# Reciprocal deviations of all layer norms by GpSimd powers in place of VectorE Newton steps

## The chip, the cores and the metric

One core of a Trainium2 chip. Times are device microseconds of one execution. The kernel is a whole decoder layer in one launch: attention, a state space mixer and a mixture of experts, each followed by a layer norm.

## What is computed

```python
x = _layernorm(x + attn(x))            # 16 heads of 128, rms-normed q and k, tanh softcap, causal
x = _layernorm(x + ssm(ctx, z=x))      # scan of 16 states over 256 channels, gated by silu(x)
x = _layernorm(x + ffn(x))             # 8 experts, the best 2 weighted, silu(h0) * h1

def _layernorm(x, axis=-1, eps=1e-05):
    m = jnp.mean(x, axis=axis, keepdims=True)
    v = jnp.var(x, axis=axis, keepdims=True)
    return (x - m) / jnp.sqrt(v + eps)
```

x is 4 x 256 x 256 float32, so there are 4 batches (b or u below) and three norms for each, 12 in all. A norm handles the 256 rows of a batch as 2 tiles of 128 partitions; the deviation of one norm is a tile of 128 x 2.

## The kernel before

The program writes out the order of every engine by hand and ties the engines with counting semaphores. Attention runs in 4 groups of 4 heads; a group has 4 units, one per batch, and unit U also projects k, q and v of the next units. The first three groups are a loop (to about 318 us), the last is written out with `ending=True`. In each unit the four heads go through `scores` (PE), `softcap` and `exps` (ACT), `mask` (POOL), `values` (PE), `invert_z` and `norm_o` (DVE), then the turned o is split by ACT (`copy_turned`) and DVE (`low_o`) and projected (`project_out`), and DVE adds the result to y_acc (`add_y`). Beside it each unit runs four of the 16 scan states (j = 0 to 3): `spread` (PE), `scan_in`, `scan`, `scan_out` (DVE), `decay` (ACT), `sum_y` (POOL). POOL also makes the factors of the rms norms: `norm_factors` is a `tensor_tensor` with ALU.pow of 128 x 16 sums against a tile `mhalf` full of -0.5, and `scale_q` uses it; `low_x2` and `low_expert` make the low parts of split float32 operands.

The norms lie in the last group and behind it. `make_x1(b)` is the norm after attention, `make_x2(b)` adds the gated mixer output and is the norm after it, and x3 is the last. All three use `layer_norm` (L961), a Python generator whose pieces, ended by `yield`, are dealt out between other DVE work: `beside(early)` (L1110) issues one piece of each stream it is given, `run(g, n)` n pieces, `mix` one piece of each in turn until all have ended. In unit u of the last group `early` is x2[u-2] and x1[u-1], `late` (3 pieces at the unit's end) is x2[u-1]; in unit 3 five pieces of x1[3] go into the end of the unit, the rest is mixed with x2[2] and the first expert's `make_steps` behind it. The pieces of a norm are: statistics of both tiles (L967), aggregates (L972), lx = variance + eps (L978), then eleven steps of `chain_steps` (the integer guess L853 and L854, then three rounds of L857, L858, L859, each waiting on a semaphore for the one before), and the normalizing pair (L983), which subtracts the mean and multiplies by the reciprocal deviation `ln_r`.

What follows a norm: x1[b] goes to ACT's `gate(b)` (silu), then POOL's `gate_y(b)` and PE's `turn_gated(b)`; x2[b] goes to PE's `turn_x2(b)`, ACT's `copy_x2(b)` and POOL's `low_x2(b)`, and from there to the router and the experts (`hidden`, `down`); x3[b] to the store of batch b by the SP queue. The experts run from about 423 us; their last sums (L1244) are followed by the four norms x3.

Of the kernel before, what the change touches and what calls it, by code (L numbers as in the profile page):

```python
# [12 lines left out]
ALU = mybir.AluOpType  # L13
# [3 lines left out]
I32 = mybir.dt.int32  # L17
ds = bass.ds

P = 128  # L20
B, T, D = 4, 256, 256
N = B * T
NT = T // P
# [10 lines left out]
RMS_EPS, LN_EPS = 1e-6, 1e-5  # L34
SCORE_SCALE = DH ** 0.5 / CAP
MAGIC = float(0x5F3759DF)
HI, LO = 0, 1
# [6 lines left out]
K_TURN, O_TURN, Q_TURN, Y_TURN, TURNS, EVACS, FIRST = 0, 2, 4, 6, 7, 6, 4  # L44
NEWTON = 3
CHAIN = 3 + 3 * NEWTON


def build(nc, xT, x, wkqv, woT, qw, kw, cosT, sinT, ctxT, in_projT, channels, x_projT,
          dt_projT, gate, experts, out):  # L50
    with ExitStack() as ctx:
        def sb(name, shape, dt=F32):
            return ctx.enter_context(nc.sbuf_tensor(name, shape, dt))
# [60 lines left out]
        lx = sb("lx", [P, B * NT])  # L114
        lt = sb("lt", [P, B * NT])
        gl = sb("gl", [P, B * NT, E])
# [683 lines left out]
        def _(dve):  # L800
# [46 lines left out]

            def chain_steps(x, y, t, first, final, s, at):

                steps = [first]
                steps.append(lambda: dve.tensor_scalar(t.bitcast(I32), x.bitcast(I32), 1, None, ALU.logical_shift_right))  # L853
                steps.append(lambda: dve.tensor_scalar(y.bitcast(I32), t.bitcast(I32), -1.0, MAGIC, ALU.mult, ALU.add))  # L854
                for k in range(NEWTON):
                    dst = final if k == NEWTON - 1 else y
                    steps.append(lambda: dve.tensor_tensor(t, y, y, ALU.mult))  # L857
                    steps.append(lambda: dve.scalar_tensor_tensor(out=t, in0=t, scalar=-0.5, in1=x, op0=ALU.mult, op1=ALU.mult))  # L858
                    steps.append(lambda dst=dst: dve.scalar_tensor_tensor(out=dst, in0=t, scalar=1.5, in1=y, op0=ALU.add, op1=ALU.mult))  # L859
                for n, make in enumerate(steps):  # L860
                    if n:
                        dve.wait_ge(s, at + n)
                    make().then_inc(s, 1)
                    yield

            def run(steps, n=CHAIN):
                for _ in range(n):
                    next(steps, None)
# [92 lines left out]
            def layer_norm(buf, b, s_step, at, s_done):  # L961
# [13 lines left out]

                def first():
                    dve.wait_ge(s_step, at + 2)
                    return dve.tensor_scalar(lx[:, n], mv[:, n, 1], LN_EPS, None, ALU.add)  # L978
                yield from chain_steps(lx[:, n], ln_r[:, n], lt[:, n], first, ln_r[:, n], s_step, at + 2)
                dve.wait_ge(s_step, at + 2 + CHAIN)  # L980
                for t in range(NT):
# [341 lines left out]
        def _(pool):  # L1323
# [66 lines left out]


            def gate_y(b):
                at = slice(b * T, (b + 1) * T)
                pool.wait_ge(s_gate, b + 1)
                pool.wait_ge(s_ysum, ((GROUPS - 1) * B + b) * 4 + 6)
                pool.tensor_tensor(gated[:, :, at], y_m[:, :, at], gate_in[:, :, at], ALU.mult).then_inc(s_gt, 1)
# [11 lines left out]
            def unit(i, u, more, splits, ending=False):  # L1408
                U = i * B + u
                mask(U, 0)  # L1410
                mask(U, 1)
                if splits and u == B - 1:
                    split_low(i + 1, V)
# [23 lines left out]
                if ending and u in (1, 2):  # L1437
                    gate_y(u - 1)
                if ending and u == 3:
                    low_x2(1)  # L1440
                sum_y(U, u, 3)
# [4 lines left out]
            for u in range(B):  # L1446
                unit(GROUPS - 1, u, u < B - 1, False, True)
            low_expert(1, 1)
            low_x2(2)
            with pool.Fori(1, E // 2) as i:  # L1450
                for p in range(2):
                    low_expert(i * 2 + p, p)


# [43 lines left out]
```

## Time and profile before

| | us |
|---|---|
| median of 3 runs | 579.91 (576.85 to 581.8) |
| profiled execution | 579.8 |
| its span | 578.1 |
| PE busy | 506.1 (88%) |
| DVE busy | 459.3 (79%) |
| ACT busy | 359.9 (62%) |
| POOL busy | 313.5 (54%) |

PE is TensorE, DVE VectorE, ACT ScalarE, POOL GpSimd. Lines such as L857 are lines of the kernel before. The granted clock of PE is a share of its full speed.

### The profile page before, as it was taken

To read this page: it belongs to the slowest core of one execution; us is meant where nothing else is said; L and a number is where in the kernel's file an instruction comes from. 1 tells how busy PE (TensorE), PEld (TensorE's weight loads), DVE (VectorE), ACT (ScalarE), POOL (GpSimd) and SP (SyncE) were. 2 spreads that over 40 slices of the span, in tenths; PEclk is the share of its full clock that TensorE was granted. 3 is DMA by queue.
4 is the path that set the end of the run, shared out by engine and by line. 5 is a ranking of instruction groups with operands and counts; after the bars stand their busy time and mean duration, and the time that the engine had idled before them with its cause. 6 is when DMAs were issued, how large, how long until landed. Compare 5 with 4: busy or idle time off the path is not lost.

```text
span 578.1 us, 9334 instructions
## 1 busy us (share of the span) xinstructions
PE 506.1 (88%) x2992; PEld 433.5 (75%) x2992; DVE 459.3 (79%) x907; ACT 359.9 (62%) x794; POOL 313.5 (54%) x224
## 2 busy tenths in 40 slices
PE   3768999898999898999898997966578999999992
PEld 1446888687898687888787886865467988888881
DVE  2959879888888897888897899899999756555658
ACT  3896888777888777878776879675224432232220
POOL 2645975986876976966976866454550120122200
PEclk9897999999999999999999999878599999999997
DMA  9100220000030000040003000000110011110002
GB/s 282 63 1 1 75 72 2 1 1 2 32 113 0 0 0 0 0 145 0 0 2 106 0 2 1 1 2 1 56 41 15 1 56 54 56 54 0 0 1 73
DMA packets 16235, 18.96 MB, mean 33 GB/s; under 512 B 2248, under 2 KB 12624, under 8 KB 16208
## 3 DMA queue, kind: packets, MB, share of 16 engines
q1 hardware_dynamic: 15104, 16.00, 8.6%
q10 hardware_dynamic: 1104, 2.62, 1.2%
q8 instruction: 14, 0.23, 0.1%
q14 instruction: 13, 0.11, 0.1%
HBM read 17.57 MB, written 1.05 MB: 32 GB/s over the span
## 4 chain that ended last, share of the span: by engine, by line
PE 37%; issue 18%; DVE 17%; POOL 17%; ACT 7%; DMA 1%; POOLq 0%; DVEq 0%; SPq 0%; ACTq 0%
PE bank L243 10%; PE bank L245 9%; PE bank L244 9%; POOL y_m L1361 7%; POOL whl L1365 3%; POOL qk L1347 3%; POOL pT L1352 2%; DVE hb L943 2%; POOL rs L1339 2%; PE bank L300 2%; PE bank L316 2%; PE bank L327 1%; ACT kT L652 1%; DVE hb L937 1%; DVE bn L967 1%
## 5 line engine op out<-in xcount | busy, mean ns | idle before, releaser
L1361 POOL TENSOR_TENSOR y_m<-y_m,hb 128x512 f32<-128x512 f32 x64 | 91.9, 1436 | 75.0 <-DVE hb L948 75.0
L943 DVE TENSOR_TENSOR_SCAN hb<-dA,hb 128x512 f32<-128x512 f32 x64 | 98.0, 1531 | 2.0
L243 PE MATMUL bank<-whl,xhl 128*128 128x512 f32 x192 | 84.5, 440 | 8.1 <-POOL whl L1365 7.4
L245 PE MATMUL bank<-whl,xhl 128*128 128x512 f32 x192 | 77.2, 402 | 0.0
L244 PE MATMUL bank<-whl,xhl 128*128 128x512 f32 x192 | 76.6, 399 | 0.0
L1406 POOL TENSOR_TENSOR whl<-wraw,whl 128x1536 fp32r<-128x1536 f32 x8 | 28.0, 3497 | 84.0 <-DVE whl L1068 84.0
L1352 POOL TENSOR_TENSOR pT<-pT,causal 128x256 f32<-128x256 f32 x64 | 55.9, 878 | 18.9 <-ACT pT L664 18.9
L672 ACT ACTIVATE dA<-delta,a_cur 128x255 f32<-128x255 f32 x128 | 59.4, 531 | 5.9 <-DVE a_cur L927 2.9
L766 ACT ACTIVATE dA<-bank 128x512 f32<-128x512 f32 x32 | 19.1, 598 | 67.8 <-PE bank L245 67.8
L1339 POOL TENSOR_TENSOR rs<-ss,mhalf 128x16 f32<-128x16 f32 x16 | 50.7, 3168 | 16.8 <-DVE ss L846 16.8
L1231 DVE TENSOR_TENSOR qk<-dA,bank 128x512 f32<-128x512 f32 x32 | 22.0, 687 | 44.0 <-PE bank L245 44.0
L243 PE MATMUL bank<-xhl,whl 128*128 128x512 f32 (+1 forms) x136 | 51.7, 380 | 2.9 <-POOL xhl L1402 1.8
L244 PE MATMUL bank<-xhl,whl 128*128 128x512 f32 (+1 forms) x136 | 51.4, 378 | 0.0
L245 PE MATMUL bank<-xhl,whl 128*128 128x512 f32 (+1 forms) x136 | 51.3, 377 | 0.0
L846 DVE TENSOR_REDUCE ss<-squares 128x4 f32<-128x516 f32 x64 | 43.6, 682 | 8.4 <-ACT squares L554 8.3
L243 PEld LDWEIGHTS bank<-whl,xhl 128*128 128x128 f32 x192 | 37.0, 193 | 15.2 <-issue 9.3
L554 ACT ACTIVATE squares<-bank 128x512 f32<-128x512 f32 x64 | 38.1, 595 | 14.1 <-PE bank L245 12.8
L300 PE MATMUL bank<-ident,qk 128*128 128x128 f32 x256 | 37.9, 288 | 9.7 <-DVE oT L920 5.5
L657 ACT ACTIVATE pT<-bank,rs 128x256 f32<-128x256 f32 x64 | 30.0, 469 | 24.0 <-PE bank L317 24.0
L937 DVE TENSOR_TENSOR hb<-du,bank 128x512 f32<-128x512 f32 x64 | 43.6, 681 | 1.8 <-PE bank L339 1.8
L948 DVE TENSOR_TENSOR hb<-hb,bank 128x512 f32<-128x512 f32 x64 | 43.4, 678 | 0.8
L300 PEld LDWEIGHTS bank<-ident,qk 128*128 128x128 f32 x256 | 29.4, 146 | 18.5 <-issue 8.9
(170 smaller groups left out, 1484.4 us busy)
## 6 DMA issues: line engine op xcount, KB each, us to landing
wraw<-in_experts SPq DMA_DIRECT2D x8, 768.0 KB, 4.8
wraw<-in_wkqv SPq DMA_DIRECT2D x9, 512.0 KB, 6.6
wo_raw<-in_woT SPq DMA_DIRECT2D x4, 512.0 KB, 3.4
wraw<-in_wkqv ACTq DMA_DIRECT2D x3, 512.0 KB, 8.5
y_acc<-in_x SPq DMA_DIRECT2D x1, 1024.0 KB, 8.3
out<-xn SPq DMA_DIRECT2D x4, 256.0 KB, 2.2
o_s<-in_xT ACTq DMA_DIRECT2D x1, 512.0 KB, 4.1
qT<-in_xT ACTq DMA_DIRECT2D x1, 512.0 KB, 5.8
```

The costliest lines, as they stand in the source:

```text
L243: pe.matmul(dst, s[HI], m[HI], start=n == 0, stop=False)
L244: pe.matmul(dst, s[HI], m[LO], start=False, stop=False)
L245: last = pe.matmul(dst, s[LO], m[HI], start=False, stop=n == len(pairs) - 1)
L300: last = pe.transpose(turn[n % 2][:, h * P:(h + 1) * P], src[:, h * DH:(h + 1) * DH], ident[:, :])
L672: last = act.activation(dA[:, j % 2, c, 1:T], delta[:, c, u * T + 1:(u + 1) * T], ACT.Exp, scale=a_cur[:, c, j:j + 1])
L846: dve.tensor_reduce(ss[:, par, x_, :], squares[:, x_ % 2], mybir.AxisListType.X, ALU.add).then_inc(s_squared, 1)
L937: dve.tensor_tensor(hb[:, j % 2], du[:, :, u * T:(u + 1) * T], bx(bc_bank[:, 0:T]), ALU.mult).then_inc(s_dbu, 1)
L943: dve.tensor_tensor_scan(h, dA[:, j % 2].rearrange("p c t -> p (c t)"), h, 0.0, ALU.mult, ALU.add).then_inc(s_scan, 1)
L948: dve.tensor_tensor(hb[:, j % 2], hb[:, j % 2], bx(bc_bank[:, T:2 * T]), ALU.mult).then_inc(s_bcfree, 1)
L1339: pool.tensor_tensor(rs[:, par], ss[:, par], mhalf[:, :, :], ALU.pow).then_inc(s_stat, 1)
L1352: pool.tensor_tensor(d, d, bcast(causal[:, :].rearrange("p (o t) -> p o t", o=1), [P, 2, P]), ALU.mult).then_inc(s_masked, 1)
L1361: pool.tensor_tensor(y, y, hb[:, j % 2], ALU.add).then_inc(s_ysum, 1)
```

## The change

The eleven steps of `chain_steps` go away for all 12 norms. DVE makes lx as before; POOL then raises it to -0.5 by one `tensor_tensor` with ALU.pow of 128 x 2 (`deviations`), and DVE's normalizing pair waits for that. The generator keeps two empty pieces between lx and the normalizing pair, where twelve pieces stood with L853 to L859, so the pair comes nine pieces sooner in the order of DVE. On POOL the powers stand: behind mask(U, 1) of units 1 to 3 for x1[u-1] and of units 2 and 3 for x2[u-2]; in unit 3 ahead of `low_x2(1)` for x1[3]; behind the last unit ahead of `low_expert(1, 1)` for x2[2], behind `low_x2(2)` for x2[3]; at the very end for x3[0] to x3[3].

```diff
-            def chain_steps(x, y, t, first, final, s, at):
-                steps = [first]
-                steps.append(lambda: dve.tensor_scalar(t.bitcast(I32), x.bitcast(I32), 1, None, ALU.logical_shift_right))
-                steps.append(lambda: dve.tensor_scalar(y.bitcast(I32), t.bitcast(I32), -1.0, MAGIC, ALU.mult, ALU.add))
-                for k in range(NEWTON):
-                    dst = final if k == NEWTON - 1 else y
-                    steps.append(lambda: dve.tensor_tensor(t, y, y, ALU.mult))
-                    steps.append(lambda: dve.scalar_tensor_tensor(out=t, in0=t, scalar=-0.5, in1=x, op0=ALU.mult, op1=ALU.mult))
-                    steps.append(lambda dst=dst: dve.scalar_tensor_tensor(out=dst, in0=t, scalar=1.5, in1=y, op0=ALU.add, op1=ALU.mult))
...
@@ layer_norm
-                def first():
-                    dve.wait_ge(s_step, at + 2)
-                    return dve.tensor_scalar(lx[:, n], mv[:, n, 1], LN_EPS, None, ALU.add)
-                yield from chain_steps(lx[:, n], ln_r[:, n], lt[:, n], first, ln_r[:, n], s_step, at + 2)
-                dve.wait_ge(s_step, at + 2 + CHAIN)
+                dve.wait_ge(s_step, at + 2)
+                dve.tensor_scalar(lx[:, n], mv[:, n, 1], LN_EPS, None, ALU.add).then_inc(s_step, 1)
+                yield
+                yield
+                yield
+                dve.wait_ge(s_step, at + 4)
@@ gpsimd
+            def deviations(b, s_step, at):
+                n = slice(NT * b, NT * (b + 1))
+                pool.wait_ge(s_step, at + 3)
+                pool.tensor_tensor(ln_r[:, n], lx[:, n], mhalf[:, 0, 0:NT], ALU.pow).then_inc(s_step, 1)
@@ unit (gpsimd)
                 mask(U, 0)
                 mask(U, 1)
+                if ending and u >= 2:
+                    deviations(u - 2, s_b[u - 2], 1)
+                if ending and u >= 1:
+                    deviations(u - 1, s_a[u - 1], 0)
...
                 if ending and u == 3:
+                    deviations(3, s_a[3], 0)
                     low_x2(1)
                 sum_y(U, u, 3)
@@ behind the units
+            deviations(2, s_b[2], 1)
             low_expert(1, 1)
             low_x2(2)
+            deviations(3, s_b[3], 1)
             with pool.Fori(1, E // 2) as i:
                 for p in range(2):
                     low_expert(i * 2 + p, p)
+            for b in range(B):
+                deviations(b, s_c[b], 0)
```

## Rows read from the trace of the kernel before

**Rows 1.** Stretches: us, busy time (instructions) of each engine, granted PE clock, DMA.

```profile
core 0: us, PE busy (x) PEld busy (x) DVE busy (x) ACT busy (x) POOL busy (x), PEclk, DMA share, GB/s
340.40:367.00 26.60, 23.17 (x138) 20.10 (x138) 24.93 (x51) 20.68 (x46) 14.90 (x13) 0.94 0.00 1
367.00:393.20 26.20, 21.12 (x130) 18.77 (x129) 24.07 (x63) 19.68 (x44) 14.61 (x12) 0.87 0.00 1
393.20:421.00 27.80, 16.80 (x81) 14.76 (x80) 25.38 (x55) 10.45 (x23) 13.16 (x10) 0.63 0.09 29
...
447.00:566.30 119.30, 118.50 (x711) 105.91 (x712) 71.96 (x153) 37.75 (x62) 21.04 (x6) 1.00 0.08 27
```

**Rows 2.** Groups by line and form, DVE: count, busy us, mean ns, idle before.

```profile
L857 DVE TENSOR_TENSOR lt<-ln_r 128x2 f32<-128x2 f32 x36 | 9.7, 288 | 0.0
```

**Rows 3.** Timeline (start, us, engine, line, tiles), DVE and POOL, unit 3.

```profile
405.11 2.66 DVE L983 TENSOR_SCALAR xn<-xn,mv,ln_r 128x256 f32<-128x256 f32 x2
407.69 3.37 DVE L858 SCALAR_TENSOR_TENSOR lt<-lt,lx 128x2 f32<-128x2 f32 x1
...
407.59 3.46 POOL L1406 TENSOR_TENSOR whl<-wraw,whl 128x1536 fp32r<-128x1536 f32 x1
```

**Rows 4.** Groups by line and form, POOL.

```profile
L1339 POOL TENSOR_TENSOR rs<-ss,mhalf 128x16 f32<-128x16 f32 x16 | 50.7, 3168 | 16.8 <-DVE ss L846 16.8
...
L1406 POOL TENSOR_TENSOR whl<-wraw,whl 128x1536 fp32r<-128x1536 f32 x8 | 28.0, 3497 | 84.0 <-DVE whl L1068 84.0
...
L1372 POOL TENSOR_TENSOR xhl<-qT,xhl 128x512 fp32r<-128x512 f32 x2 | 2.6, 1276 | 0.0
```

**Rows 5.** Timeline, POOL and DVE, unit 1: a scan inside a power.

```profile
346.85 2.91 POOL L1339 TENSOR_TENSOR rs<-ss,mhalf 128x16 f32<-128x16 f32 x1 [0.69 <-DVE ss L846]
...
348.25 1.23 DVE L943 TENSOR_TENSOR_SCAN hb<-dA,hb 128x512 f32<-128x512 f32 x1
```

**Rows 6.** Timeline, ACT and DVE, unit 1.

```profile
355.50 1.06 ACT L646 ACTIVATE oT<-bank 128x512 fp32r<-128x512 f32 x2
...
356.49 1.26 DVE L920 TENSOR_TENSOR oT<-bank,oT 128x512 fp32r<-128x512 f32 x2
```

**Rows 7.** Timeline, PE, ACT and POOL, unit 2 (idle time before, and its releaser).

```profile
373.12 0.46 PE L327 MATMUL bank<-v_s,pT 128*128 128x129 f32 x2 [0.58 <-DVE o_s L958]
...
381.81 1.58 PE L300 MATMUL bank<-ident,o_s 128*128 128x128 f32 x8 [2.57 <-DVE o_s L958]
...
382.88 1.15 ACT L646 ACTIVATE oT<-bank 128x512 fp32r<-128x512 f32 x2
...
371.27 1.28 POOL L1361 TENSOR_TENSOR y_m<-y_m,hb 128x512 f32<-128x512 f32 x1 [0.82 <-DVE hb L948]
...
374.00 2.91 POOL L1339 TENSOR_TENSOR rs<-ss,mhalf 128x16 f32<-128x16 f32 x1 [0.76 <-DVE ss L846]
```

**Rows 8.** Timeline, PE and DVE, unit 3.

```profile
405.41 0.64 PE L329 MATMUL bank<-v_s,pT 128*128 128x129 f32 x2
...
411.66 1.97 PE L300 MATMUL bank<-ident,o_s 128*128 128x128 f32 x8 [5.18 <-DVE o_s L958]
...
420.27 0.69 DVE L1103 TENSOR_TENSOR y_acc<-y_acc,bank 128x512 f32<-128x512 f32 x1 [0.91 <-PE bank L245]
```

**Rows 9.** Timeline, POOL, DVE and PE, the step into the experts.

```profile
421.87 1.26 POOL L1402 TENSOR_TENSOR xhl<-u_s,xhl 128x512 fp32r<-128x512 f32 x1 [1.15 <-ACT xhl L688]
...
422.52 0.63 DVE L978 TENSOR_SCALAR lx<-mv 128x2 f32<-128x2 f32 x1
...
431.66 0.47 PE L243 MATMUL bank<-xhl,whl 128*128 128x512 f32 x1 [1.07 <-DVE qk L1231]
...
435.68 0.66 PE L374 MATMUL bank<-ident,xn 128*128 128x128 f32 x4 [1.00 <-DVE xn L983]
...
446.10 0.66 PE L374 MATMUL bank<-ident,xn 128*128 128x128 f32 x4 [0.65 <-DVE xn L983]
```

**Rows 10.** Timeline, DVE, the last 12 us.

```profile
566.26 1.65 DVE L1244 SCALAR_TENSOR_TENSOR xn<-bank,cwt,xn 128x256 f32<-128x256 f32 x4
...
574.00 1.38 DVE L983 TENSOR_SCALAR xn<-xn,mv,ln_r 128x256 f32<-128x256 f32 x4
```

More of the change, by code:

```diff
@@ L35 @@
 SCORE_SCALE = DH ** 0.5 / CAP
-MAGIC = float(0x5F3759DF)
 HI, LO = 0, 1
@@ L44 @@
 K_TURN, O_TURN, Q_TURN, Y_TURN, TURNS, EVACS, FIRST = 0, 2, 4, 6, 7, 6, 4
-NEWTON = 3
-CHAIN = 3 + 3 * NEWTON
 def build(nc, xT, x, wkqv, woT, qw, kw, cosT, sinT, ctxT, in_projT, channels, x_projT,
@@ L114, in build @@
         lx = sb("lx", [P, B * NT])
-        lt = sb("lt", [P, B * NT])
         gl = sb("gl", [P, B * NT, E])
@@ L846, in squares_of, with run @@
                 dve.tensor_reduce(ss[:, par, x_, :], squares[:, x_ % 2], mybir.AxisListType.X, ALU.add).then_inc(s_squared, 1)
-            def chain_steps(x, y, t, first, final, s, at):
-                steps = [first]
-                steps.append(lambda: dve.tensor_scalar(t.bitcast(I32), x.bitcast(I32), 1, None, ALU.logical_shift_right))
-                steps.append(lambda: dve.tensor_scalar(y.bitcast(I32), t.bitcast(I32), -1.0, MAGIC, ALU.mult, ALU.add))
-                for k in range(NEWTON):
-                    dst = final if k == NEWTON - 1 else y
-                    steps.append(lambda: dve.tensor_tensor(t, y, y, ALU.mult))
-                    steps.append(lambda: dve.scalar_tensor_tensor(out=t, in0=t, scalar=-0.5, in1=x, op0=ALU.mult, op1=ALU.mult))
-                    steps.append(lambda dst=dst: dve.scalar_tensor_tensor(out=dst, in0=t, scalar=1.5, in1=y, op0=ALU.add, op1=ALU.mult))
[L860 to L866, printed above, removed]
+            def run(steps, n):
                 for _ in range(n):
```

## The prediction

> **What bounds the kernel now.** I read the page first, then the table of stretches, the groups by line, and the timelines of DVE, POOL, PE and ACT from 318 us on. All that the diff touches lies in the last group of heads, in the step from it into the experts (421 to 447 us) and in the last 12 us; before 318 us nothing is changed, and I give it 0. The stretches [rows 1] are units 1, 2 and 3 of the last group, and the experts. PE is busy 23.2 of 26.6, 21.1 of 26.2, then 16.8 of 27.8 us, at granted clocks of 0.94, 0.87 and 0.63; DVE is busy over 90% of each. In these units DVE sets the pace more and more, and PE waits. From 447 to 566.3 PE is busy 118.5 of 119.3 us and no norm runs: nothing to gain. After that only DVE works.
>
> **What is removed.** Eleven DVE instructions on 2 columns for each of 12 norms, 132 in all: 9 Newton steps and 2 of the integer guess. The first of the three Newton lines holds 9.7 us in 36 instructions [rows 2]. The mean is 0.29 us although most take 0.15: a few took over 3. The timeline shows where these stood: the Newton step begun at 407.69 took 3.37 us and ended with POOL's 3.46 us subtraction begun at 407.59. The normalizing pair ahead of it took 2.66 us beside POOL's work [rows 3], where four of them in the tail take 1.38 [rows 10]. So a DVE instruction with both inputs in SBUF, or of the normalizing kind, can stand still until POOL's instruction ends. That is the larger part of what the change can take off the path; the arithmetic itself is 0.07 to 0.15 us a step.
>
> **What is added.** Twelve POOL powers on 2 columns, each between lx and the normalizing. The trace has only the power of norm_factors, on 16 columns: 2.91 us undisturbed [rows 5], 3.17 in the mean [rows 4]. That is the upper bound (columns cost nothing). POOL's subtractions of 512 and 1536 columns take 1.276 and 3.497 us [rows 4], that is 2.17 ns a column and 0.17 us fixed; the fixed part is the lower bound. With it a power costs (2.91 - 0.17) / 16 = 0.17 us a column, so two columns cost 0.51. I take 0.5, since the subtractions grow with their columns and a power does more for each. The hand-over back to DVE I put at 0.1 us. A power does not seem to hold DVE up: within the one from 346.85 to 349.76 a scan, with two SBUF inputs, took 1.23 us [rows 5], as undisturbed ones do.
>
> The Trainium skill (GPSIMD Engine Reference, section 4.1 Engine selection) speaks against such a move: elementwise work on two inputs belongs on VectorE, GpSimd being about twice as slow. Taken at its word a power would be 0.3 us (an estimate, twice the 0.15 of a DVE step), and the sum, with two powers in a row at the end, about 0.4 us better than mine. The 128x16 power of 2.91 us [rows 5] disagrees: this operation is far dearer on GpSimd than twice. What the rule leaves out is that one power replaces eleven instructions.
>
> **The sum**, by stage; each shift is against the stage's own old times:
>
> - *Unit 1* carries x1[0]. Its eleven steps cover some 4 us of DVE, but ACT is full here: it copies oT until 355.50 + 1.06 = 356.56, after a table load and the gate's silu, and DVE's second subtraction low_o ended at 357.75 [rows 6]. Without the steps it follows the copy directly: 356.6 + 0.7 = 357.3. **-0.4**; the rest of the 4 us becomes waiting.
> - *Unit 2* carries x2[0] and x1[1]. PE waited 0.58 us for norm_o(0) and 2.57 us for norm_o(3) at 381.81 [rows 7]. Free of the steps norm_o(3) can come 2.7 us earlier, soon after PE's last values. ACT is the cover again: its oT copies from 382.88 stand behind the gate's table load and move only some 0.7 us, and low_o then follows them more closely by 0.5: **-1.2** on scan_out(2), on POOL's sum_y and gate_y behind it and on PE's turn. The two powers (1.0 us) stand on POOL ahead of sum_y(0), mask(2) and norm_factors, and POOL idled 0.82 us ahead of that sum_y and 0.76 ahead of norm_factors [rows 7]: they are hidden. Without that idle time, mask(3), the values of head 3 and norm_o(3) would all be late by up to 1.0.
> - *Unit 3* carries x2[1] and x1[2], with nothing left to fill PE. The heads go in turn (PE values, DVE norm_o); the last values ended at 405.41 + 0.64 = 406.05, but DVE stood in the two stalls of [rows 3], and norm_o(3) released PE only at 411.66, after 5.18 us idle [rows 8]. Without the stalls: 406.05 + 0.6 for the reciprocal and norm_o = 406.7, so 5.0 earlier. The two normalizing pairs now stand between heads 0 and 1, and expert_high(0, 1) with them; they meet mask and sum_y on POOL, and I take 0.4 back. Turns, copies, projection and the sum in y_acc at 420.27 move along: **-4.6**.
> - *421 to 447.* Here POOL's order costs. The power of x1[3] stands ahead of low_x2(1), which began at 421.87 and on which PE's first expert waited. Now POOL first waits for lx (last ended 422.52 + 0.63 = 423.15, free of its own stall 422.67), then the power, then the scan that has started: some 1.9 us late. But PE waited further on anyway, 1.07 us for make_h and 1.00 for x2[2] at 435.68 [rows 9]; both go. The power of x2[2] ends just as low_expert(1, 1) follows on POOL, and I let DVE's normalizing lose that race and stand for that subtraction's 3.4 us, with make_h behind it. Left over at PE's second half of hidden(1): **-0.6**. The wait of 0.65 for x2[3] at 446.10 [rows 9] goes too: **-0.7**, with 0.1 behind it.
> - *Tail.* The last rows are summed 566.26 to 567.91, then statistics to 569.2. x3[0] and x3[1] are normalized next (1.37; their powers were done by 567.2), then aggregates and lx of x3[2] and x3[3] to 570.9, two powers (1.0), two hand-overs (0.2), the last pair (0.7): 572.8, where it was 575.38 [rows 10]. **-2.6**; the stores follow as before.
>
> Sum: 0.4 + 1.2 + 4.6 + 0.6 + 0.7 + 2.6 = 10.1. The profiled execution took 579.8 (span 578.1 and 1.7 around it), against a median of 579.91: 579.8 - 10.1 = **569.7**.
>
> **Rivals.**
>
> 1. *The power is slow; slower than before.* At 2.91 us each POOL becomes the bound. Unit 1: 2.9 less 0.69 idle ahead of norm_factors [rows 5] less 0.3 of reserve = +1.9. Unit 2: 5.8 less 1.6 idle less the 2.7 won on norm_o(3) = +1.5. Unit 3: the powers delay norm_o(1) and all behind it by 1.6 more, -3.0. The step: low_x2(1) 4.3 late less PE's waits of 2.1 = +2.2. Tail: powers of x3[1] end at 572, those of x3[2] and x3[3] at 579: +4.4. Together +7.0: 586.8. On the line between 0.5 and 2.91 it decides from 1.9 us a power. Against it stands the growth by column [rows 4]. Chance 0.09.
> 2. *The standing still moves to the normalizing pairs.* They come early now, beside POOL's masks and sum_y. If each loses, units 1 and 2 give 0, unit 3 2.6 (a sum_y of 1.3 and a mask of 0.7 lost), the step 0, the tail 2.6: 574.6. For it: the pair of 2.66 us [rows 3]. Against it: DVE only stands still where POOL began first. Chance 0.20.
> 3. *A power holds DVE up for its whole length.* Eight of 0.5 us before 447 give back 4.0: 573.7. Against it: the scan of 1.23 us inside one [rows 5]. Chance 0.05. The Trainium skill (SBUF — State Buffer, section Who interferes with whom) would have it so: whoever issues first keeps the shared ports for the whole instruction. By that rule the time is this rival's; it fits [rows 3], but the scan's row disagrees with it for the power.
> 4. *The clock stays up in unit 3.* The granted clock was 0.63 there [rows 1], mostly the lower level of 1.2 GHz, and PE had idled between the heads. With PE less idle the projection would not take the 5 us that end in the sum at 420.27 but half of it, and turns and values 2 less: -14 in all, 565.5. Chance 0.08. The contrary, such a slow projection in unit 2, costs about 2 and lies in my range.
>
> **The numbers.** My sum has 0.58. About 1% is what a measurement of this kernel can tell from no change: faster is below 574.1, slower above 585.7. Faster: my sum, rival 4 and a third of rival 2, 0.72. Slower: rival 1, 0.09. The rest, 0.19, is within 1%. The range, 564 to 577, reaches from rival 4 over rivals 2 and 3 with the 2 us of a slow projection; rival 1 is left out above it.
>
> **What would show it.** Powers of 128x2 at 0.4 to 0.7 us on POOL. No 2-column DVE instruction beyond 1 us between 340 and 450. PE's idle time ahead of the first turn of o in unit 3 down from 5.18 to about 1. low_x2(1) starting behind a power and a scan. The end of DVE 5 us after the last row sum, not 7.5. I am wrong if POOL no longer idles ahead of norm_factors, if the normalizing pairs take 2 us or more in most units, or if PE's waits in the units stay while DVE has gaps.

## The result, and the profile after

The changed kernel takes 574.52 us in the median (573.58 to 575.02), the kernel before in the same comparison 580.16 (576.85 to 581.88). The ratio is 0.9898, with a 95% interval of 0.9876 to 0.9921: 1% faster. 569.7 was predicted, with a range of 564 to 577. The time is inside the range, and the direction is right, but only 5.6 us of 10.1 came. The prediction drew its line for "faster" at 574.1, and 574.52 lies just above it. The profiled execution took 573.77, its span is 571.7 (before 579.8 and 578.1).

From the page of the changed kernel, first the busy time of each engine, then the chain that ended last, by engine:

```profile
PE 506.7 (89%) x2992; PEld 434.9 (76%) x2992; DVE 439.0 (77%) x775; ACT 359.5 (63%) x794; POOL 323.3 (57%) x236
...
PE 42%; POOL 20%; issue 18%; DVE 9%; ACT 8%; DMA 1%; POOLq 0%; DVEq 0%; SPq 0%; ACTq 0%
```

DVE fell from 17% of the chain to 9%. The stretches of units 1, 2 and 3 and of the experts, with the columns of [rows 1]:

```profile
340.70:367.00 26.30, 23.04 (x139) 20.05 (x138) 21.45 (x40) 20.59 (x46) 15.56 (x14) 0.94 0.00 1
367.00:392.50 25.50, 21.28 (x129) 18.83 (x128) 20.38 (x40) 19.54 (x44) 15.98 (x14) 0.87 0.00 1
392.50:414.80 22.30, 14.80 (x82) 12.96 (x81) 18.28 (x32) 10.48 (x23) 14.71 (x12) 0.77 0.12 36
...
441.50:560.00 118.50, 117.70 (x689) 104.90 (x688) 69.14 (x138) 37.65 (x62) 21.05 (x6) 0.99 0.09 27
```

DVE has 3.5 us less work in unit 1 and 3.7 less in unit 2 (24.93 and 24.07 before), but the units became only 0.3 and 0.6 us shorter. Unit 3 lost 5.5 us.

Both traces, and those of the experiments, can be cut at the same instructions: the first scan_in of units 1, 2 and 3, the y sum of unit 3 (the add at 420.27 in [rows 8]), the first matmul of the experts, the second group of logits (PE L379, L383 before), PE's end; the tail runs from the last row sum to the end of DVE. Lengths in us; "start" is where unit 1 begins.

| kernel | start | unit 1 | unit 2 | unit 3 | to first expert | to logits | experts | tail |
|---|---|---|---|---|---|---|---|---|
| before | 340.50 | 26.51 | 26.17 | 27.09 | 2.92 | 29.47 | 113.97 | 9.12 |
| after | 340.82 | 26.20 | 25.52 | 21.55 | 5.35 | 27.32 | 115.96 | 6.96 |
| shift | +0.32 | -0.31 | -0.65 | -5.54 | +2.43 | -2.15 | +1.99 | -2.16 |
| predicted | 0 | -0.4 | -1.2 | -4.6 | -1.3, the two together | | 0 | -2.6 |
| x3_only | 340.40 | 26.55 | 26.44 | 27.13 | 2.92 | 29.57 | 113.97 | 6.96 |
| x12_only | 340.72 | 27.76 | 25.51 | 21.56 | 5.35 | 27.25 | 115.39 | 9.13 |
| low_x2_first | 340.65 | 27.25 | 25.79 | 21.71 | 2.92 | 29.57 | 114.45 | 6.96 |
| no_power | 340.81 | 27.23 | 28.00 | 22.83 | 2.92 | 28.89 | 114.45 | 6.23 |
| two_powers | 340.51 | 26.74 | 27.33 | 22.35 | 6.01 | 27.19 | 115.46 | 8.14 |
| pair_late | 341.09 | 27.09 | 24.49 | 22.24 | 5.35 | 27.91 | 114.44 | 6.03 |
| before_expert_later | 340.59 | 25.01 | 25.99 | 23.29 | 5.53 | 27.53 | 115.46 | 9.13 |
| x3_pair_late | 340.96 | 27.39 | 25.87 | 21.75 | 5.35 | 27.34 | 115.98 | 6.02 |
| expert_early | 340.95 | 27.32 | 25.84 | 21.74 | 2.91 | 29.13 | 114.45 | 6.96 |
| early_and_late | 340.72 | 27.28 | 25.81 | 21.72 | 2.91 | 29.13 | 114.46 | 6.02 |
| three_places | 340.57 | 26.24 | 26.77 | 19.79 | 2.94 | 29.15 | 114.45 | 6.03 |

The shifts of the after row add up to -6.1; the spans differ by 6.4.

The timeline of unit 3 (start, us, engine, line, tiles, idle time before and its releaser), DVE, then PE. It answers to [rows 3] and [rows 8]:

```profile
396.69 0.73 DVE L962 TENSOR_SCALAR xn<-xn,mv,ln_r 128x256 f32<-128x256 f32 x2 [0.35 <-POOL ln_r L1375]
397.34 0.42 DVE L936 TENSOR_TENSOR o_s<-bank,rz 128x256 f32<-128x256 f32 x1
397.67 1.71 DVE L1047 CAST whl<-wraw 128x1536 fp32r<-128x1536 f32 x1
399.38 1.46 DVE L962 TENSOR_SCALAR y_acc<-y_acc,mv,ln_r 128x256 f32<-128x256 f32 x2
...
401.32 0.46 PE L323 MATMUL bank<-v_s,pT 128*128 128x129 f32 x2 [2.51 <-DVE o_s L936]
...
406.04 1.97 PE L296 MATMUL bank<-ident,o_s 128*128 128x128 f32 x8 [0.29 <-DVE o_s L936]
```

PE now waits 0.29 us ahead of its turn of o, where it waited 5.18. Part of that wait has moved up: 2.51 us ahead of the values of head 2, because between two norm_o DVE stands in the cast (1.71 here; the same cast in three_places, at 397.76, takes 0.95) and in the normalizing pair of x1[2] (1.46, where an undisturbed pair takes 0.73).

The step into the experts, POOL, PE and DVE in order of time. It answers to [rows 9]:

```profile
416.59 1.55 POOL L1375 TENSOR_TENSOR ln_r<-lx,mhalf 128x2 f32<-128x2 f32 x1 [1.36 <-DVE lx L955]
418.13 1.26 POOL L1387 TENSOR_TENSOR xhl<-u_s,xhl 128x512 fp32r<-128x512 f32 x1
...
419.44 0.59 PE L239 MATMUL bank<-xhl,whl 128*128 128x512 f32 x1 [4.28 <-POOL xhl L1387]
...
421.94 3.49 POOL L1391 TENSOR_TENSOR whl<-wraw,whl 128x1536 fp32r<-128x1536 f32 x1
...
422.00 3.90 DVE L962 TENSOR_SCALAR xn<-xn,mv,ln_r 128x256 f32<-128x256 f32 x2 [0.82 <-POOL ln_r L1375]
```

low_x2(1) stands behind the power of x1[3], and that power took 1.55 us instead of 0.70: it began while a DVE scan was running (416.42 to 417.65) and ended 0.49 us behind it. PE waits 4.28 us where it waited 1.84. At 422.00 the pair of x2[2] stands still for the whole of low_expert, as foreseen. The granted clock (seventh figure) shows that PE was slow at that time. Stretches of the changed kernel, the first expert matmuls and the first after the second logits:

```profile
419.40:423.40 4.00, 3.96 (x10) 3.12 (x11) 3.14 (x8) 0.60 (x1) 3.37 (x3) 0.57 0.00 0
...
450.00:454.00 4.00, 4.00 (x22) 3.93 (x21) 2.58 (x16) 1.49 (x2) 0.00 (x0) 0.57 0.01 4
```

and the kernel before, over its own first expert matmuls:

```profile
423.00:427.00 4.00, 3.81 (x17) 3.19 (x18) 3.93 (x11) 0.60 (x1) 2.05 (x3) 1.00 0.00 0
```

PE ran its first nine matmuls mostly at the lower level (1.2 GHz): they begin 0.43 us apart instead of 0.23, and the tenth comes 3.75 us behind the first (2.16 before). Nothing that PE waits for later takes these 1.6 us up, so they are lost here. PE is still in this work when the pair ends at 425.90. And right after the second logits there is a second such period, which before and seven of the experiments do not have.

It is tempting to put the first period down to the 4.28 us of idling ahead of it. An experiment described below, x3_only, speaks against that: there PE idles 1.84 us, as before, and its first expert matmuls are just as slow.

```profile
423.44 0.63 PE L243 MATMUL bank<-xhl,whl 128*128 128x512 f32 x1 [1.84 <-POOL xhl L1416]
...
423.40:427.40 4.00, 3.96 (x10) 3.12 (x11) 3.93 (x11) 0.60 (x1) 2.06 (x2) 0.57 0.00 0
```

In x3_only the slowness costs nothing in the end: two later waits shrink from 1.07 and 1.00 us to 0 and 0.59, and the second logits come after 29.57 us (29.47 before).

The tail, DVE and POOL, to be held against [rows 10]:

```profile
562.12 1.65 DVE L1223 SCALAR_TENSOR_TENSOR xn<-bank,cwt,xn 128x256 f32<-128x256 f32 x4
...
566.56 0.29 DVE L955 TENSOR_SCALAR lx<-mv 128x2 f32<-128x2 f32 x2
566.80 1.51 POOL L1375 TENSOR_TENSOR ln_r<-lx,mhalf 128x2 f32<-128x2 f32 x2 [3.29 <-DVE lx L955]
567.53 1.55 DVE L962 TENSOR_SCALAR xn<-xn,mv,ln_r 128x256 f32<-128x256 f32 x4 [0.68 <-POOL ln_r L1375]
```

From the end of the row sums (563.77) to the end of DVE (569.08) it is 5.3 us; before it was 7.5.

### The profile page after: what moved, and what is told of

Its sections match the earlier page's. It is cut to its first block, busy times and chain, and to the rows that moved or that the text cites. A ratio compares the mean times of both kernels' runs of the same rounds, so it can differ in the third digit from the quotient of the medians.

```text
span 571.7 us, 9214 instructions
## 1 busy us (share of the span) xinstructions
PE 506.7 (89%) x2992; PEld 434.9 (76%) x2992; DVE 439.0 (77%) x775; ACT 359.5 (63%) x794; POOL 323.3 (57%) x236
## 4 chain that ended last, share of the span: by engine, by line
PE 42%; POOL 20%; issue 18%; DVE 9%; ACT 8%; DMA 1%; POOLq 0%; DVEq 0%; SPq 0%; ACTq 0%
PE bank L239 11%; PE bank L240 11%; PE bank L241 11%; POOL y_m L1340 8%; POOL pT L1331 3%; POOL whl L1344 3%; POOL qk L1326 3%; PE bank L296 2%; POOL rs L1318 2%; PE bank L312 2%; PE bank L323 1%; DVE hb L921 1%; ACT kT L648 1%; DVE hb L915 1%; DMA ctx_s<-in_ctxT 1%
## 5 line engine op out<-in xcount | busy, mean ns | idle before, releaser
L239 PE MATMUL bank<-xhl,whl 128*128 128x512 f32 (+1 forms) x136 | 52.4, 385 | 4.3 <-POOL xhl L1387 4.3
L240 PE MATMUL bank<-xhl,whl 128*128 128x512 f32 (+1 forms) x136 | 52.1, 383 | 0.0
L241 PE MATMUL bank<-xhl,whl 128*128 128x512 f32 (+1 forms) x136 | 51.9, 382 | 0.0
```

The costliest lines, as they stand in the source:

```text
L239: pe.matmul(dst, s[HI], m[HI], start=n == 0, stop=False)
L240: pe.matmul(dst, s[HI], m[LO], start=False, stop=False)
L241: last = pe.matmul(dst, s[LO], m[HI], start=False, stop=n == len(pairs) - 1)
```

## The experiments

The theory: the gain is the end of the standing still in unit 3 and the shorter chain of the tail; what is missing went to POOL's order ahead of the first expert, and to the pairs that stand beside POOL's work. Against it: the powers themselves cost (their length, or ports), or the lost part was never in these places. Ratios are to the kernel before, run beside each.

### Only the norms of the tail, only the others

x3_only keeps the Newton steps in x1 and x2, x12_only in x3:

```diff
+                if power:
+                    dve.tensor_scalar(lx[:, n], mv[:, n, 1], LN_EPS, None, ALU.add).then_inc(s_step, 1)
...
+                    dve.wait_ge(s_step, at + 4)
+                else:
...
+                    yield from chain_steps(lx[:, n], ln_r[:, n], lt[:, n], first, ln_r[:, n], s_step, at + 2)
```

> Powers in the four last norms (x3) alone, Newton steps kept in x1 and x2. Theory A (the gain is made of separate stages: the tail gives 2.2, the stalls of unit 3 give 5.5, the step into the experts gives some back): 2.2 us less than before, about 578, ratio 0.996; DVE's end 6.9 to 7.0 us after the start of the last row sum, where it was 9.1. Theory B (the tail is worth nothing by itself, the stores hide it): no change, ratio 1.000.

Measured: 577.47 (576.28 to 577.77), ratio 0.9962 (0.9938 to 0.9986). The lengths of all stages are those of before to 0.3 us, except the tail: 6.96 instead of 9.12. Theory A held.

> Powers in x1 and x2, Newton steps kept in x3: the complement. Theory A: 574.5 + 2.2 = 576.7, ratio 0.994, and the tail back at 9.1 us. Unit 3 from its first scan input to the sum in y_acc 21.5 us as in the changed kernel, against 27.1 before. Theory B: as the changed kernel, 574.5.

Measured: 576.64 (574.18 to 576.96), ratio 0.9935 (0.9911 to 0.9959). Units 2 and 3 and the step are those of after to 0.1 us, the tail is that of before. The two gains, 0.38% and 0.65% (each known to 0.24%), make 1.03%, and the whole change brings 1.02%: within these intervals the halves add up. Unit 1 is the exception: 27.76 at a granted clock of 0.88, with the same instructions that take 26.20 at 0.94 in after. More on that at no_power.

### What a power costs

Powers of 1, 2, 4, 8 and 16 columns at the start of POOL's program, and two multiplications for comparison:

```diff
+            for k, w in enumerate((1, 2, 4, 8, 16)):
+                pool.tensor_tensor(wc[:, k, 0:w], wa[:, 0:w], wb[:, 0:w], ALU.pow)
+            for k, w in enumerate((2, 16)):
+                pool.tensor_tensor(wc[:, 5 + k, 0:w], wa[:, 0:w], wb[:, 0:w], ALU.mult)
```

> The changed kernel, and at POOL's idle start powers of 1, 2, 4, 8 and 16 columns and multiplications of 2 and 16 columns, on spare tiles. Theory A (a fixed part and a part by column, from 0.70 us at 2 and 2.91 at 16): 0.39 + 0.158 a column, so 0.54, 0.70, 1.02, 1.65, 2.91. Theory B (steps of several columns): 1, 2 and perhaps 4 columns alike at 0.70. The multiplications 0.2 us for both. Time as the changed kernel.

The groups by line and form of this kernel's first 11 us, POOL (L1359 power, L1361 multiplication; count, busy us, mean ns):

```profile
L1359 POOL TENSOR_TENSOR wc<-wa,wb 128x16 f32<-128x16 f32 x1 | 2.9, 2899 | 0.0
...
L1359 POOL TENSOR_TENSOR wc<-wa,wb 128x2 f32<-128x2 f32 x1 | 0.7, 708 | 0.0
L1359 POOL TENSOR_TENSOR wc<-wa,wb 128x1 f32<-128x1 f32 x1 | 0.6, 556 | 0.1
...
L1361 POOL TENSOR_TENSOR wc<-wa,wb 128x16 f32<-128x16 f32 x1 | 0.2, 221 | 0.0
...
L1361 POOL TENSOR_TENSOR wc<-wa,wb 128x2 f32<-128x2 f32 x1 | 0.2, 195 | 0.0
```

(2899 - 556) / 15 = 156 ns a column and 400 ns fixed. The growth by column was right (0.17 taken). The fixed part was not: the 0.17 us of the subtractions is that of a simple operation (the multiplications here have 0.19), a power has twice that. So 0.70 a power, not 0.5. The kernel's one execution took 575.09 us, as after.

### Two powers in place of one

```diff
+                pool.tensor_tensor(lt[:, n], lx[:, n], mhalf[:, 0, 0:NT], ALU.pow)
                 pool.tensor_tensor(ln_r[:, n], lx[:, n], mhalf[:, 0, 0:NT], ALU.pow).then_inc(s_step, 1)
```

> The changed kernel with each power issued twice (once into a spare tile), 24 in all at 0.70 us. Theory A: hidden in units 1 and 2 (at most 0.3 to 0.6 each, since POOL had 0.0 idle left ahead of norm_factors but ACT sets the pace), 0.7 in unit 3, 0.7 in the step, 1.4 in the tail: 574.5 + 3.2 = 577.7. Theory B (POOL has become the bound of the units): 8 powers of 0.7 in the last group and 1.4 in the tail, +7: 581.5.

Measured: 578.25 (577.69 to 579.41), ratio 0.9973 (0.9953 to 0.9993), 0.75% or some 4 us above after. By stage against after: unit 1 +0.5, unit 2 +1.8, unit 3 +0.8, first expert +0.7, tail +1.2. So the length of a power does lie on the path once it is 0.7 longer, and at 1.4 us a power three quarters of the gain are gone. (How the 4 us divide among the units is less sure; see no_power.) It doesn't show that the first 0.7 cost as much, since POOL's idle time is used up first: in after POOL no longer idles ahead of the norm_factors of unit 2, which starts at 373.80, where it started at 374.00 after 0.76 idle [rows 7].

### No power at all

The twelve powers are left out, and DVE copies lx to ln_r in their place, so the root is missing from the result:

```diff
+                dve.wait_ge(s_step, at + 3)
+                dve.tensor_scalar(ln_r[:, n], lx[:, n], 1.0, None, ALU.mult).then_inc(s_step, 1)
...
-                    deviations(3, s_a[3], 0)
```

> The changed kernel without any power: DVE makes the factor by one multiplication of lx by 1, so the normalizing multiplies by the variance plus eps and not by its root's reciprocal; the root is left out. It shows what the powers and the waits for POOL cost in all. Theory A: the step gains 2.4 (low_x2(1) starts at once), the tail 1.4 to 1.8 (two powers and two hand-overs), unit 3 about 0.5 (0.35 wait for the power, less standing still of the cast and pairs), units 1 and 2 nothing: 574.5 - 4.5 = 570. Theory B (the powers are hidden everywhere but in the tail): 572.7.

Measured: 574.93 (572.89 to 575.93), ratio 0.9907 (0.9876 to 0.9939). Neither theory held: without any powers it is no faster than after. The table shows where the time went in the profiled execution. The places that the theory names did get better: first expert 2.92 instead of 5.35, tail 6.23 instead of 6.96. But unit 2 grew by 2.5 us and unit 3 by 1.3. A stretch of unit 2 that holds most of its projection, in no_power:

```profile
390.00:396.00 6.00, 6.00 (x35) 5.95 (x35) 3.81 (x8) 1.51 (x4) 1.30 (x1) 0.68 0.00 0
```

and the corresponding one in the kernel before:

```profile
388.00:393.20 5.20, 4.68 (x37) 4.55 (x37) 4.59 (x9) 2.84 (x6) 1.82 (x2) 0.90 0.00 0
```

35 matmuls in 6.0 us of PE at a granted clock of 0.68, against 37 in 4.7 at 0.90; the y sum of this unit waited 1.92 us for PE (0.30 before). The work is the same; the period at the lower level fell onto PE's densest part instead of onto its waits. Pairs also stood still that do not in after: 1.59 us in unit 2, 2.16 in unit 3 (at 400.31), and in the step the pair of x1[3], 3.71 (at 425.19).

Whether the edit itself brought the low period there is not shown. The period moves without any edit to a unit's work: unit 1, with the same instructions, has 26.51 us at a granted clock of 0.94 in before and 25.01 at 1.00 in before_expert_later. The four executions of no_power run from 572.89 us, at a mean granted clock of 0.966, to 575.93 at 0.950, and the profiled one (575.35, 0.950) is one of the slow ones. Differences of 1 to 2 us in one unit of one profile are therefore no verdict on an edit, and this run sets no price on the powers by itself: leaving them out also moved the pairs.

### The wait ahead of the first expert

low_x2(1) ahead of the power of x1[3]:

```diff
-                    deviations(3, s_a[3], 0)
                     low_x2(1)
+                    deviations(3, s_a[3], 0)
```

> The changed kernel with low_x2(1) ahead of the power of x1[3] on POOL. Theory A (PE's first expert waits for low_x2(1), which waits for lx, the scan and the power): PE's wait of 4.28 us falls to about 2.0, the experts start 2.2 to 2.4 us earlier, and nothing behind takes it back, since PE is busy without a gap from there: 572.3. Theory B (the next wait, for x2[2] or make_h, takes it back): less than 0.7 us gained.

Measured: 574.13 (573.38 to 574.48), ratio 0.9904 (0.9882 to 0.9925): the same as after. Its timeline, PE and DVE:

```profile
418.32 0.50 PE L239 MATMUL bank<-xhl,whl 128*128 128x512 f32 x1 [1.84 <-POOL xhl L1387]
...
423.32 3.85 DVE L962 TENSOR_SCALAR xn<-xn,mv,ln_r 128x256 f32<-128x256 f32 x2 [0.82 <-POOL ln_r L1375]
...
427.92 0.68 PE L239 MATMUL bank<-xhl,whl 128*128 128x512 f32 x1 [2.17 <-DVE qk L1210]
```

PE starts 2.43 us sooner after the y sum, again after 1.84 idle, and at full clock. It then arrives at its next half before DVE has got out of the pair and made h, and waits 2.17: to logits it takes 29.57 where after takes 27.32. Nearly all is given back: theory B. Nor is the low period of the clock avoided. It follows this second wait:

```profile
427.90:431.90 4.00, 3.98 (x11) 3.14 (x12) 3.59 (x12) 2.25 (x4) 0.00 (x0) 0.57 0.62 197
```

The stand of 3.90 us in after costs nothing only because PE is late itself. One thing is kept: the stretch behind the second logits has a granted clock of 1.00, and the experts take 114.45 instead of 115.96.

So low_expert(1, 1) was put ahead of the two powers as well, to let DVE's pairs come after it. Against the changed kernel:

```diff
+                    low_x2(1)
+                    low_expert(1, 1)
                     deviations(3, s_a[3], 0)
-                    low_x2(1)
+                    deviations(2, s_b[2], 1)
...
-            deviations(2, s_b[2], 1)
-            low_expert(1, 1)
             low_x2(2)
```

> The changed kernel with POOL's order low_x2(1), low_expert(1, 1), power of x1[3], power of x2[2], sum_y(3). Theory A (low_x2_first gained nothing because the pair of x2[2] stood 3.85 us behind low_expert(1, 1) and PE then waited 2.17 us for make_h; with low_expert begun ahead of the powers the pair stands still for nothing): PE's first expert starts 2.4 us earlier and the wait for make_h is under 0.3: 572.2. Theory B (another wait takes it, the low part of expert 1 or the gate of the last batch): 574.

Measured: 572.67 (571.79 to 574.08), ratio 0.9879 (0.9833 to 0.9925). The timeline, POOL, DVE and PE:

```profile
418.67 4.50 POOL L1391 TENSOR_TENSOR whl<-wraw,whl 128x1536 fp32r<-128x1536 f32 x1
...
423.87 0.74 DVE L962 TENSOR_SCALAR y_acc<-y_acc,mv,ln_r 128x256 f32<-128x256 f32 x2 [1.62 <-POOL ln_r L1375]
...
425.49 1.67 DVE L962 TENSOR_SCALAR xn<-xn,mv,ln_r 128x256 f32<-128x256 f32 x2 [0.81 <-POOL ln_r L1375]
...
427.90 0.47 PE L239 MATMUL bank<-xhl,whl 128*128 128x512 f32 x1 [1.72 <-DVE qk L1210]
```

The stand of 3.85 is gone, but low_expert began beside a scan and took 4.50 itself, and DVE then waited 1.62 and 0.81 for the powers. PE's wait went from 2.17 to 1.72 and not to almost nothing. The median is 1.8 us below that of after; the profile shows 0.6 in the step (32.04 from y sum to logits, 32.67 in after) and 1.5 in the clock of the experts, and 1.6 more in the units than in after, so that its span, 571.3, is 0.4 below. Its four executions (571.79 to 574.08) overlap those of after (573.58 to 575.02), and so do the intervals of the ratios. That it is faster than after is likely and not shown; still less do these runs tell how much would be the order and how much the clock.

### Where the pairs stand

Nine more empty turns of DVE's round between lx and the pair, in all norms:

```diff
-                yield
-                yield
-                yield
+                for _ in range(12):
+                    yield
```

> The changed kernel with nine more empty pieces, so that the normalizing pair stands in DVE's order where it stood before, behind norm_o(3) or close ahead of it. Theory A (the earlier place matters: late, the pairs of unit 3 meet sum_y(1), low_x2(0) and low_expert(0, 0) on POOL again, 2.7 us and more): unit 3 takes 2 to 5 us longer than the changed kernel's 21.5, in all 576.5 to 579. Theory B (only the Newton steps stood still in a way that mattered): within 0.7 us of 574.5.

(Eleven pieces stood between lx and the pair before, and two in the changed kernel; hence nine.)

Measured: 572.67 (571.5 to 573.11), ratio 0.987 (0.9833 to 0.9907). Both theories expected a longer time. All four executions are below the nine of after, though the intervals of the ratios overlap. Unit 3 is 0.7 us longer, though, and the timeline shows that the pairs fared worse, and what came of it, DVE and PE:

```profile
401.79 1.68 DVE L961 TENSOR_SCALAR xn<-xn,mv,ln_r 128x256 f32<-128x256 f32 x2
...
403.93 4.25 DVE L961 TENSOR_SCALAR y_acc<-y_acc,mv,ln_r 128x256 f32<-128x256 f32 x2
...
404.07 1.97 PE L296 MATMUL bank<-ident,o_s 128*128 128x128 f32 x8 [0.59 <-DVE o_s L936]
...
409.43 0.58 PE L239 MATMUL bank<-wo_hl,oT 128*128 128x256 f32 x1 [3.40 <-DVE oT L898]
```

PE gets its turn of o 2 us sooner (404.07, 406.04 in after), since no pair stands between the heads; but the pair of 4.25 us behind the last norm_o holds low_o up, and PE waits 3.40 us for it (1.41 in after). What this profile gains over after lies elsewhere: tail -0.9 and experts -1.5.

The tail by itself: two more empty turns between lx and the pair, in the norms of x3 alone.

```diff
-                yield from layer_norm(xn, 2 + r, s_c[2 + r], 0, s_fin)
+                yield from layer_norm(xn, 2 + r, s_c[2 + r], 0, s_fin, 4)
```

(The last argument is the number of empty turns between lx and the pair; all other norms keep 2.)

> The changed kernel with two more empty pieces in the four x3 norms alone, so that the pairs of x3[0] and x3[1] stand behind lx of x3[2] and x3[3] and cover their powers. Theory A (the tail's 6.96 us from the last row sum hold 2.7 us in which the pairs delay the last powers and then nothing covers these): tail 4.1 us, 571.7. Theory B (the better tail of pair_late came from elsewhere): tail 6.9, 574.5.

Measured: 574.25 (573.47 to 575.09), ratio 0.9909 (0.9876 to 0.9943): the same as after. DVE and POOL of its tail:

```profile
567.38 2.66 DVE L961 TENSOR_SCALAR xn<-xn,mv,ln_r 128x256 f32<-128x256 f32 x8
...
567.41 1.70 POOL L1374 TENSOR_TENSOR ln_r<-lx,mhalf 128x2 f32<-128x2 f32 x2 [2.00 <-DVE lx L955]
```

All eight normalizings now lie in one row, the first four of them over the last powers, and DVE no longer waits 0.68 for them. The tail is 6.02, 0.94 less. The tail of 4.1 in the expectation was a misreading of pair_late's trace, whose tail is 6.03. And 0.9 us of a profile don't show in this median.

Both together (early_and_late):

> Both of the two preceding edits. If they are independent: 574.5 - 2.3 - 2.8 = 569.4.

Measured: 572.61 (571.19 to 573.19), ratio 0.9876 (0.9842 to 0.9911). The stages are those of expert_early to 0.1 us, with the tail at 6.02; the median is that of expert_early too, and not the 569.4 of the expectation, which took the medians of the two to add up.

Last, on top of both edits, the pairs of x1[2] and x2[1] and no others behind unit 3's low_o and cast, out of the heads and out of low_o's way:

```diff
-                yield from layer_norm(y_acc, b, s_a[b], 0, s_mid)
+                yield from layer_norm(y_acc, b, s_a[b], 0, s_mid, 18 if b == 2 else 2)
...
-                yield from layer_norm(xn, b, s_b[b], 1, s_x2)
+                yield from layer_norm(xn, b, s_b[b], 1, s_x2, 18 if b == 1 else 2)
```

> Both edits, and the pairs of x1[2] and x2[1] moved behind low_o and the cast of unit 3 (16 more empty pieces). Theory A (in unit 3 the pairs stand still 1.5 us between the heads; out of the chain of heads norm_o(3) ends 2 us earlier, as it did in pair_late, and y_acc's sum with it): unit 3 19.8 instead of 21.5, 567.7. Theory B (the pairs stand still behind low_expert(0, 0) and hold up scan_in(2) and the gate, which takes it back): 569.4 or more.

Measured: 569.64 (568.26 to 570.39), ratio 0.9822 (0.9788 to 0.9856). The timeline of unit 3, DVE and PE:

```profile
404.21 0.42 DVE L936 TENSOR_TENSOR o_s<-bank,rz 128x256 f32<-128x256 f32 x1
...
409.50 0.73 DVE L961 TENSOR_SCALAR xn<-xn,mv,ln_r 128x256 f32<-128x256 f32 x2
410.14 0.72 DVE L961 TENSOR_SCALAR y_acc<-y_acc,mv,ln_r 128x256 f32<-128x256 f32 x2
...
404.69 1.97 PE L296 MATMUL bank<-ident,o_s 128*128 128x128 f32 x8 [0.29 <-DVE o_s L936]
```

Both pairs run undisturbed. PE's turn of o comes 11.11 us behind the unit's start, where after needs 13.50, and the unit takes 19.79 instead of 21.55 (21.72 in early_and_late): the mechanism is that of theory A, the time, 569.64, rather that of B. This version is the fastest of all: 1.8% below the kernel before, and 0.8 points below after, with intervals that don't overlap. It keeps the powers and is rid of the standing still in unit 3. In the step it gains less, 32.09 us from the y sum to the logits for 32.67 in after: the wait ahead of the first expert falls from 4.28 to 1.74, but PE waits 1.72 later on, and the low period of the clock follows.

### The standing still without the powers

What if the Newton steps stay, and only POOL's long subtraction moves away from them? In the kernel before, low_expert(0, 0) behind gate_y(2):

```diff
-                    low_expert(0, 0)
...
                     gate_y(2)
+                    low_expert(0, 0)
```

> The kernel before, Newton steps and all, with nothing changed but POOL's low_expert(0, 0) put behind gate_y(2) in unit 3. Theory A (the gain of unit 3 was the standing still behind POOL, not the arithmetic): the Newton step of 3.37 us there is gone, norm_o(3) releases PE 3 to 4 us earlier, and the kernel gains 2 to 4 us, since low_expert(0, 0) then stands ahead of sum_y(2) and low_x2(1): 576.5 to 578. Theory B (arithmetic): no gain, 580.

Measured: 576.98 (576.44 to 578.38), ratio 0.9949 (0.993 to 0.9967). The timeline of unit 3, DVE, PE and POOL; the first two rows answer to [rows 3]:

```profile
403.37 2.66 DVE L983 TENSOR_SCALAR xn<-xn,mv,ln_r 128x256 f32<-128x256 f32 x2
...
405.95 0.15 DVE L858 SCALAR_TENSOR_TENSOR lt<-lt,lx 128x2 f32<-128x2 f32 x1
...
406.69 1.97 PE L300 MATMUL bank<-ident,o_s 128*128 128x128 f32 x8 [1.96 <-DVE o_s L958]
...
412.54 4.39 POOL L1406 TENSOR_TENSOR whl<-wraw,whl 128x1536 fp32r<-128x1536 f32 x1
...
418.11 2.25 POOL L1402 TENSOR_TENSOR xhl<-u_s,xhl 128x512 fp32r<-128x512 f32 x1
```

With all 132 small instructions in place, the Newton step of 3.37 us takes 0.15, PE's wait ahead of the turn of o falls from 5.18 to 1.96, and unit 3 from 27.09 to 23.29. That is 3.8 of the 5.5 us that the change won there. The pair of 2.66 still stands. The first expert comes 2.6 us later, as low_expert now stands ahead of low_x2(1). So in unit 3 most of what the change brought can be had by ending one stand beside POOL, without fewer instructions.

## Why the prediction was right and where it was off

The span is 3.7 us longer than the sum gave; the rest of the 4.8 us is what lies around it (2.1 instead of 1.7 us) and that the profiled execution is 0.75 below its median.

- **Unit 3: right in mechanism, 0.9 us too small.** -5.5 for -4.6. PE's turn of o came 5.0 us sooner in the unit, and 0.6 more came behind it. PE waits 0.29 us ahead of it where I expected about 1. The collisions that I had put at 0.4 did happen (cast 1.71, pair 1.46), and PE's waits ahead of the values of heads 1 to 3 rose from 0.70, 0.82 and 1.04 to 0.51, 2.51 and 1.47, together by 1.9. three_places, where the pairs are out of the way, takes 1.8 us less. The granted clock of the unit rose from 0.63 to 0.77, a small part of rival 4.
- **Unit 1: right**, -0.3 for -0.4, in this one profile; with the clock's share varying by more than that, it can't be told closer.
- **Unit 2: right up to ACT's copy, then half lost.** scan_out(2) moved from 385.26 to 384.09, the 1.2 us foreseen, and ACT's copy behind the turn from 389.53 to 388.36. But the y sum moved by 0.6 only, and waited 0.82 for PE's projection. That began 1.0 us sooner, at 388.17, and its first matmuls still ran at the lower level (0.59 from 384.5 to 390). My -1.2 assumed a projection that simply moves along.
- **The step: wrong by 1.6 us** (+0.3 for -1.3). low_x2(1) was to be 1.9 late and was 2.4 late: the power is 0.2 longer, and I had let it run first and low_x2(1) stand behind the scan, while it was the power itself that stood beside the scan (1.55 for 0.70) and ended 0.49 behind it. The gains of 1.07, 1.00 and 0.65 came, all three waits are gone. The unforeseen term is the clock: nine matmuls mostly at the lower level, 1.6 us, which I had put at nothing. Late start and clock make 2.1; 0.5 more than counted was won behind them, of which a fourth wait that went (0.22, on DVE's row sum) is one part and the rest is not traced.

  Why the low period fell there stays open. In the seven kernels in which PE idled 4.28 us or more ahead of the first expert, the granted clock of the next 4 us was 0.50 to 0.59; of the seven in which it idled 1.84 or less, x3_only had 0.57 there too, five (low_x2_first, no_power, expert_early, early_and_late, three_places) had such a period some 9.5 us later, behind a second wait of 1.5 to 2.2 us, and before had none in the step.

  The first part of the forecast, -0.6, is also thinner than it looks: the terms given for it, 1.9 late less waits of 2.07, make -0.2. That the pair would lose the race against low_expert was right (3.90), but it costs nothing in after and 2.2 us in low_x2_first.
- **Experts: a term that was missing.** 118.5 of 119.3 us busy, "nothing to gain", and nothing to lose, I thought. It became 2.0 us longer. The granted clock of 0.57 from 450 to 454 accounts for 4.00 x 0.43 = 1.7. The experts take 115.4 to 116.0 in six of the kernels (after, x12_only, two_powers, before_expert_later, x3_pair_late, and widths, which is not in the table) and 114.0 to 114.5 in the others. All six had idled 4.28 us or more ahead of the first expert; so had pair_late, however, and it kept 114.44. What decides it stays open.
- **Tail: right, 0.4 us too large.** -2.2 for -2.6, by the two powers of 0.70 where I had 0.5. x3_only shows the same tail without the rest.
- **The power: 0.70, not 0.5**, from the fixed part. It is at the upper edge of the 0.4 to 0.7 given as a sign.
- **The signs.** No DVE instruction on 2 columns took 1 us or more between 340 and 450. One sign of being wrong did come: POOL no longer idles ahead of norm_factors, neither in unit 1 (0.69 before) nor in unit 2 (0.76). It did no harm in after, where norm_factors starts 6.37 us behind the start of unit 1 (6.35 before) and 6.78 behind that of unit 2 (6.99). As a sign of being wrong it was badly chosen; it says that the reserve is used up, and two_powers shows what that means.
- **A reading.** Of the 36 instructions of L857 one took over 3 us (3.19, in the step), not a few; the one of 3.37 us is of L858.
- **The chances.** Rival 3's 573.7 lies below 574.1 and belonged with "faster", not with "within 1%". The result is on the line between the two: 574.52 is above 574.1, while the ratio, 0.9898, is just past 1%.

**The rivals.** Rival 1 was put well: on the line from after (0.70 us, 0.9898) to two_powers (1.40 us, 0.9973) the gain is gone at about 1.65 us a power, where I had 1.9. Rival 2 was partly there: three pairs stood (1.46, 1.15, 3.90), and the eight normalizings of y_acc as a group went from 2.9 to 4.1 us. Its time, 574.6, is that of the result, but not its reason: with its pairs out of the way unit 3 is 1.8 us shorter, and the pair of 3.90 delays nobody in after, where this rival took back 4.9. That its time fits is chance. Rival 3 did not happen, as these rows of the changed kernel's timeline, POOL and DVE in unit 1 and POOL in unit 3, show:

```profile
347.19 2.92 POOL L1318 TENSOR_TENSOR rs<-ss,mhalf 128x16 f32<-128x16 f32 x1
...
348.85 1.22 DVE L921 TENSOR_TENSOR_SCAN hb<-dA,hb 128x512 f32<-128x512 f32 x1
...
395.96 1.51 POOL L1375 TENSOR_TENSOR ln_r<-lx,mhalf 128x2 f32<-128x2 f32 x2
```

The scan began and ended within the 16-column power, at its usual length. Beside the two-column powers the pair begun at 396.69 took its usual 0.73. By the rule of the Trainium skill (SBUF — State Buffer, section Who interferes with whom: whoever issues first keeps the shared ports for the whole instruction) the scan could not have ended there; for POOL's power behind a DVE scan the traces agree with the rule (1.55 for 0.70). Rival 4's clock of unit 3 rose only to 0.77; what I did not consider was the clock falling elsewhere.

On the rule that speaks against such a move (the Trainium skill, GPSIMD Engine Reference, section 4.1 Engine selection): one power costs 0.70 us against 0.15 for a VectorE step, nearly five times and not twice, and the move still gains. It trades eleven dependent steps for one operation, and takes two-input instructions off DVE at the times when POOL's subtractions run. Much of the 0.70 us is the power and not the engine: a multiplication of 2 columns took POOL 0.20.

## What to carry to other kernels

Before a chain of tiny VectorE instructions is made shorter, look for the one or two of them that stand beside a long GpSimd instruction: here moving that GpSimd instruction gave 3.8 of 5.5 us in the unit with the arithmetic untouched. An operation put on another engine's queue is paid by what stands behind it there, but only as far as no later wait would have taken the same time: in low_x2_first one did, and nearly nothing was won. Place the consumers of the new result where no long GpSimd instruction runs beside them. That is not simply later: all pairs nine pieces later had one of them stand 4.25 us (pair_late), while with the same powers three chosen moves of order took the gain from 1.0% to 1.8% (three_places).

## What the runs showed of the hardware

- A GpSimd power on 128 partitions takes 0.40 us and 0.156 us a column (0.56, 0.71, 1.01, 1.64, 2.90 for 1, 2, 4, 8, 16 columns); a multiplication takes 0.20 for 2 and 0.22 for 16.
- The block between VectorE and GpSimd is not symmetric for a power. It waited for a DVE scan (1.55 us at 416.59), a GpSimd subtraction did too (4.50 and 4.39 instead of 3.49), but DVE's scan ran on within a power (1.22 at 348.85). Beside GpSimd subtractions, sums and masks, DVE's pairs took up to 4.25 us instead of 0.73.
- PE's granted clock in one stage can differ though the instructions are the same. Unit 1 took 26.51 us at 0.94 in before and 25.01 at 1.00 in before_expert_later, 26.20 at 0.94 in after and 27.76 at 0.88 in x12_only. After idling 1.84 us the first expert matmuls ran at full clock in before and low_x2_first and at 0.57 in x3_only; after 4.28 us they had 0.57 in after. In after such periods, of 1.6 and 2.0 us, are about as much as my sum lacks in all (3.7). In x3_only one cost nothing, since later waits took it up.
